# LayerNorm output split into f16 halves by tokens and transposed by DMA instead of by TensorE

### What does this kernel compute?

```python
x = x + LN(attention(LN(x)))      # cosformer: linear attention, 16 heads of 16, relu on q and k
x = x + LN(ffn(LN(x)))            # 256 -> 1024 -> 1024 -> 256, weights of +1 and -1 by booleans

def ffn(x):
    h = concatenate([x, -x], axis=-1)
    h = relu(s0 * (h @ w0)) * 2
    h = relu(s1 * (h @ w1)) * 2
    return s2 * (h @ w2)
```

### What was edited?

ScalarE now copies all of the normalized rows `ob` (SBUF, by tokens) to `xk_hi` in f16 and VectorE writes the rest to `xk_lo`, each in one instruction of 128x1024 elements. The SP queue then issues, once both are there, the first quarter of the store of `x1n`, 16 transposing transfers of 128x128 f16 from SBUF to SBUF (`xk_hi` to `x2_hi`, `xk_lo` to `x2_lo`), and the rest of the store. The first layer waits for all 16. TensorE's transposes of these rows are gone.

```diff
--- before.py
+++ after.py
@@ -54,6 +54,7 @@
 G = 4
 GW = E // G
 PW = 2 * HD
+X2 = 16 * 2 * KE * T
 NP = E // PW
 VW = PW + 1
 EPS_DEN = 1e-4
@@ -130,6 +131,8 @@
         ob = sb("ob", [P, T, E])
         k_sum = sb("k_sum", [P, KE, 2, 1])
         raw = qsc[0][:].rearrange("p s h c -> p (s h) c")
+        xk_hi = sb("xk_hi", [P, T, E], F16)
+        xk_lo = sb("xk_lo", [P, T, E], F16)
         x2_hi = sb("x2_hi", [P, KE, CH], F16)
         x2_lo = sb("x2_lo", [P, KE, CH], F16)
         h1_hi = sb("h1_hi", [P, KF, CH], F16)
@@ -229,9 +232,9 @@
         s_x1n = sem("x1n_ready")
         s_x1 = sem("x1_stored")
         s_xn2 = sem("xn2_ready")
-        s_x2p = sem("x2_in_psum")
-        s_x2h = sem("x2_hi_ready")
-        s_x2l = sem("x2_lo_ready")
+        s_xkh = sem("xk_hi_ready")
+        s_xkl = sem("xk_lo_ready")
+        s_x2 = sem("x2_transposed")
 
         s_hp = sem("h_in_psum")
         s_hh = sem("h_hi_ready")
@@ -280,13 +283,20 @@
             def load_xr(c):
                 src = pick(x_c, c)
                 if not isinstance(c, int) or c > 0:
-                    sp.wait_ge(s_x1, c * 16)
+                    sp.wait_ge(s_x1, c * 32)
                 sp.dma_start(x1n[:].rearrange("p t e -> p (t e)"), src).then_inc(s_xr, 16)
 
             def store_x1(c):
                 dst = pick(out_c, c)
-                sp.wait_ge(s_xn2, c * T + T)
-                sp.dma_start(dst, x1n[:].rearrange("p t e -> p (t e)")).then_inc(s_x1, 16)
+                x1 = x1n[:].rearrange("p t e -> p (t e)")
+                sp.wait_ge(s_xkl, c + 1)
+                sp.dma_start(dst[:, 0:E], x1[:, 0:E]).then_inc(s_x1, 16)
+                for src, dst2 in ((xk_hi, x2_hi), (xk_lo, x2_lo)):
+                    for h in range(KE):
+                        for t in range(T):
+                            sp.dma_start(dst2[:, h, t * P:(t + 1) * P], src[:, t, h * P:(h + 1) * P],
+                                         transpose=True).then_inc(s_x2, 16)
+                sp.dma_start(dst[:, E:T * E], x1[:, E:T * E]).then_inc(s_x1, 16)
 
             sp.dma_start(xa[:].rearrange("p t e -> p (t e)"), x_c[0]).then_inc(s_xa, 16)
             sp.dma_start(ident[:], ident_d).then_inc(s_ident, 16)
@@ -426,13 +436,6 @@
                     if t % 2:
                         last.then_inc(s_op, 1)
 
-            def transpose_x2(c):
-                pe.wait_ge(s_xn2, c * T + T)
-                for h in range(KE):
-                    for t in range(T):
-                        last = nc.tensor.transpose(wp[h][:, t * P:(t + 1) * P], ob[:, t, h * P:(h + 1) * P], ident[:])
-                    last.then_inc(s_x2p, 1)
-
             def hidden(f, n, w, hi, lo, kn, then=lambda: None):
 
                 j = n % KF
@@ -452,7 +455,7 @@
                 last.then_inc(s_hp, 1)
 
             def layer0(f):
-                pe.wait_ge(s_x2l, f * KE + KE)
+                pe.wait_ge(s_x2, f * X2 + X2)
                 for j in range(KF):
                     hidden(f, j, w0, x2_hi, x2_lo, KE)
 
@@ -521,10 +524,9 @@
             scaled(1)
             attend(1)
             pe.wait_ge(s_den, 8)
-            transpose_x2(0)
             pe.wait_ge(s_kv, NB * T + 3)
             pe.wait_ge(s_ffw, 6)
-            pe.wait_ge(s_x2l, KE)
+            pe.wait_ge(s_x2, X2)
             hidden(0, 0, w0, x2_hi, x2_lo, KE)
             pe.wait_ge(s_kv, (NB + 1) * T)
             for n in range(1, 8):
@@ -565,12 +567,11 @@
             pe.wait_ge(s_att, 3 * KE)
             layer2(0, 0)
             pe.wait_ge(s_kv, (NB + 3) * T)
-            transpose_x2(1)
             sum_kv(NB + 2, 1)
             sum_kv(NB + 2, 2)
             layer2(0, 1)
             pe.wait_ge(s_hl, 2 * KF - 1)
-            pe.wait_ge(s_x2l, 2 * KE)
+            pe.wait_ge(s_x2, 2 * X2)
             hidden(1, 0, w0, x2_hi, x2_lo, KE)
             project_q(NB + 2)
             layer2(0, 2)
@@ -609,12 +610,10 @@
                 layer1(f, 5)
                 sum_kv(a, 2)
                 pe.wait_ge(s_kv, a * T + T)
-                transpose_x2(c)
                 layer1(f, 6)
                 sum_kv(a, 3)
                 if last:
                     close_acc()
-                pe.wait_ge(s_x2l, c * KE + KE)
                 project_q(a)
                 layer1(f, 7)
                 pe.wait_ge(s_att, c * KE + 2 * KE)
@@ -719,9 +717,9 @@
                 nc.scalar.activation(att_hi[:, k, :], att[:, k, :], ACT.Copy).then_inc(s_ath, 1)
 
             def split_x2(c):
-                for h in range(KE):
-                    act.wait_ge(s_x2p, c * KE + h + 1)
-                    nc.scalar.activation(x2_hi[:, h, :], wp[h][:], ACT.Copy).then_inc(s_x2h, 1)
+                act.wait_ge(s_xn2, c * T + T)
+                after(act, s_x2, c * X2)
+                nc.scalar.activation(xk_hi[:], ob[:], ACT.Copy).then_inc(s_xkh, 1)
 
             def hidden(f, n):
                 act.wait_ge(s_hp, f * 2 * KF + n + 1)
@@ -1032,7 +1030,7 @@
                                         ALU.subtract).then_inc(s_atl, 1)
 
             def bias_o(c):
-                after(dve, s_x2p, c * KE)
+                after(dve, s_xkh, c)
                 for i in range(2):
                     dve.wait_ge(s_op, c * 2 + i + 1)
                     nc.vector.tensor_tensor(
@@ -1050,10 +1048,8 @@
                 variance(ln_2, c)
 
             def split_x2(c):
-                for h in range(KE):
-                    dve.wait_ge(s_x2h, c * KE + h + 1)
-                    nc.vector.tensor_tensor(x2_lo[:, h, :], wp[h][:], x2_hi[:, h, :], ALU.subtract
-                                            ).then_inc(s_x2l, 1)
+                dve.wait_ge(s_xkh, c + 1)
+                nc.vector.tensor_tensor(xk_lo[:], ob[:], xk_hi[:], ALU.subtract).then_inc(s_xkl, 1)
 
             def hidden(f, n):
                 dve.wait_ge(s_hh, f * 2 * KF + n + 1)
@@ -1323,7 +1319,7 @@
 
             def add_fo(f):
                 dst = pick(out_c, f)
-                pool.wait_ge(s_x1, f * 16 + 16)
+                pool.wait_ge(s_x1, f * 32 + 32)
                 pool.wait_ge(s_fo, f * T + 2 * T)
                 pool.dma_start(dst, fo[:].rearrange("p t e -> p (t e)"), accum_op=ALU.add).then_inc(s_free, 16)
```

### What did one profiled run look like?

How to read it: one execution, slowest core, us unless ns; L and a number is a source line. 1 busy time by engine, 2 the same in 40 slices (tenths; PEclk the granted TensorE clock), 3 DMA queues, 4 the chain that set the end, 5 groups by cost and what they waited for, 6 DMA issues and landing times.

```text
span 1013.1 us, 18419 instructions
## 1 busy us (share of the span) xinstructions
PE 965.7 (95%) x6897; PEld 569.5 (56%) x6897; DVE 662.7 (65%) x1416; ACT 424.2 (42%) x837; POOL 102.4 (10%) x125
## 2 busy tenths in 40 slices
PE   9999749899999999999999999999999999999995
PEld 8777434565565656556564545464646464555543
DVE  5778886667858576685847675858585757575231
ACT  5666543354534434453433434333343333434231
POOL 1101110202002020200202020202020201101000
PEclk9999969999999999999999999999999999999998
DMA  7111101021030212103011111120302121111011
GB/s 216 64 41 62 63 22 63 1 85 22 6 99 0 83 21 83 21 4 78 3 63 22 63 21 62 21 68 15 81 15 70 36 47 41 21 42 21 21 22 21
DMA packets 16434, 45.79 MB, mean 45 GB/s; under 512 B 3472, under 2 KB 5776, under 8 KB 16400
## 3 DMA queue, kind: packets, MB, share of 16 engines
q1 hardware_dynamic: 14096, 36.95, 10.9%
q0 software_dynamic: 2304, 8.39, 5.3%
HBM read 28.56 MB, written 16.78 MB: 45 GB/s over the span
## 4 chain that ended last, share of the span: by engine, by line
PE 79%; DVE 10%; issue 5%; ACT 5%; DMA 0%; ACTq 0%; POOLq 0%; DVEq 0%
PE ffp L343 44%; PE wp L343 17%; PE yp L343 11%; PE yp L413 3%; DVE att L1022 2%; DVE att L1017 2%; PE wp L433 2%; ACT xn L689 1%; PE acc L382 1%; DVE ln_stats L909 1%; ACT v_f L713 1%; DVE h_lo L904 1%; ACT q_all L704 1%; DVE att L1027 1%; PE wp L413 1%
## 5 line engine op out<-in xcount | busy, mean ns | idle before, releaser
L343 PE MATMUL ffp<-h_hi,w 128*128 128x512 f16 x1024 | 389.8, 381 | 7.2 <-DVE h_lo L904 7.2
L343 PE MATMUL ffp<-h_lo,w 128*128 128x512 f16 x1024 | 389.1, 380 | 0.0
L904 DVE SCALAR_TENSOR_TENSOR h_lo<-ffp,h_hi 128x512 f16<-128x512 f32 x192 | 130.6, 683 | 218.0 <-ACT h_hi L729 217.9
L729 ACT ACTIVATE h_hi<-ffp 128x512 f16<-128x512 f32 x192 | 113.9, 593 | 276.2 <-PE ffp L343 276.2
L343 PEld LDWEIGHTS ffp<-h_hi,w 128*128 128x128 f16 x1024 | 100.2, 98 | 144.5 <-DVE h_lo L904 25.1
L343 PEld LDWEIGHTS ffp<-h_lo,w 128*128 128x128 f16 x1024 | 100.4, 98 | 111.6 <-issue 1.1
L343 PE MATMUL yp<-w,h_hi 128*128 128x256 f16 x512 | 114.0, 273 | 0.3 <-DVE h_lo L904 0.3
L343 PE MATMUL yp<-w,h_lo 128*128 128x256 f16 x512 | 113.9, 272 | 0.0
L1022 DVE RECIPROCAL att<-att 128x512 f32<-128x512 f32 x32 | 107.2, 3351 | 0.4
L1328 POOL DMA_DIRECT2D out<-fo x16 | 14.3, 892 | 618.8 <-ACT fo L735 618.8
L713 ACT ACTIVATE v_f<-kv,pos_cols 128x264 f32<-128x264 f32 x128 | 58.2, 510 | 30.3 <-DVE kv L957 29.6
(11 more groups left out here) (138 smaller groups left out, 1427.9 us busy)
## 6 DMA issues: line engine op xcount, KB each, us to landing
xa<-x SPq DMA_DIRECT2D x16, 512.0 KB, 3.4
pos_rows<-pos_rows_in SPq DMA_DIRECT2D x16, 512.0 KB, 4.6
x1n<-x SPq DMA_DIRECT2D x16, 512.0 KB, 3.3
out<-x1n SPq DMA_DIRECT2D x16, 512.0 KB, 5.1
out<-fo POOLq DMA_DIRECT2D x16, 512.0 KB, 5.3
h_hi<-k SPq DMA_DIRECT2D x2, 512.0 KB, 6.9
qsc<-wkv_t SPq DMA_DIRECT2D x1, 512.0 KB, 5.2
h_lo<-k SPq DMA_DIRECT2D x1, 512.0 KB, 4.5
```

The lines of the kernel that those rows point to most:

```text
L343: return nc.tensor.matmul(dst, lhs, rhs, start=start, stop=stop)
L729: nc.scalar.activation(dst, hidden_bank(n)[:], ACT.Relu).then_inc(s_hh, 1)
L904: return nc.vector.scalar_tensor_tensor(out=dst, in0=src, scalar=scalar, in1=hi, op0=sign_op, op1=ALU.subtract)
```

### How fast was the old version?

| what | before |
|---|---|
| median of three runs | 1011.75 us (1011.26 to 1014.27) |
| profiled execution: its own time, its span | 1014.85 us, 1013.1 us |
| TensorE matmul busy | 965.7 us, 95% |
| TensorE weight load busy | 569.5 us, 56% |
| VectorE busy | 662.7 us, 65% |
| ScalarE busy | 424.2 us, 42% |
| GpSimd busy | 102.4 us, 10% |
| chain that ended last | PE 79%, DVE 10%, issue 5%, ACT 5% |
| x1n<-x, 512 KB, from issue to landing | 3.3 us |
| out<-x1n, 512 KB, from issue to landing | 5.1 us |
| granted clock of TensorE, mean | 0.985 of full speed |

### Faster or slower?

Slower: a run takes 22.8% more time than it did.

| | before | after |
|---|---|---|
| median | 1013.01 us (1011.26 to 1014.42) | 1244.28 us (1242.49 to 1244.62) |
| span of the profiled execution | 1013.1 us | 1242.6 us |
| TensorE busy | 965.7 us | 981.0 us |
| granted clock of TensorE, mean | 0.985 | 0.903 |

The kernel after takes 1.2279 times as long, with a 95% interval of 1.2259 to 1.2299: 231 us more.

A forecast was written before the change was run, and what follows sets the result against it. TensorE was taken to bound the kernel. 1011.75 us plus 139 us of net waits (transpose gain already deducted) plus 32 us of half clock gave 1183 us, lowered to 1175 us as some chunks may hide a little; range 1040 to 1310 us.

The forecast's parts named there:

- The direction and the place of the wait: Slower, chance 0.88: TensorE waits at each chunk's first layer for transfers issued serially on the SP queue.
- 16 waits of 9.8 us: Before each chunk's first layer: last transfer issued at 822.6, landing 825.9, against TensorE ready at 816.1; net 139 us.
- The price of a transposing issue: On the SP queue: 1.0 us per transposing transfer, estimated as twice the plain step since short elements must be placed.
- The base: The plain step on the SP queue: transfers issued back to back step by about 0.5 us.
- The landing: End of each chunk's transfer chain: a transfer lands 3.3 us after its issue, read from plain transfers.
- The gain on TensorE: 128 transposes taken from TensorE save 17.8 us in all, 1.1 us for each of 16 chunks.
- The clock: After each chunk's wait TensorE loses 2 us to half clock, 32 us in all.
- The forecast's way to a faster kernel: All transfers land in the 8.5 us before the first layer, keeping the whole 17.8 us: 994 us; chance of faster 0.08.

### Why was the prediction right?

**Main cause.** The change puts sixteen transposing transfers, issued one behind another on one queue, ahead of each chunk's first layer. Each occupies the queue for 1.26 us, and moving less does not shorten that: with 32 source rows in place of 128 in each transfer the kernel took 1243.39 us (one run), the same as the 1244.28 us of the change. With eight transfers a chunk in place of sixteen it took 1058.48 us. That is 20 us of issuing a chunk, and TensorE has 9.3 us of other work from the first issue on in a typical chunk. It stands still for 12.1 us there and for 223.0 us in all. With the sixteen transfers alone taken out (the first layer reading the untransposed halves) the kernel took 1007.28 us. The 237.3 us of span between the two are made up of two parts: TensorE idles 208.9 us more for its operands (223.0 us for the transfers against 14.1 us for the split in chunk 0), and its busy time is 28.6 us longer (981.0 against 952.4 us), which is the half clock after the waits.

**The direction and the place of the wait held.** The forecast was slower, 1175 us with a range of 1040 to 1310 us, by a wait of TensorE at the first layer for a serial chain of issues on the SP queue. 1244.28 us lies inside, with 231 us of loss where 163 us were forecast. The trace shows the wait at that product and no other long one: the next kind, for the low half `h_lo` of a hidden layer, adds up to 11.1 us. What was off is the sizes: the forecast has 16 waits of 9.8 us, 157 us, and the trace has 223.0 us. Of the 66 us between them, 26 are chunk 0, 11 are chunk 1, and 29 are 2 us more in each of the other fourteen.

**The price of a transposing issue was too low: 1.0 us forecast, 1.26 us measured.** The estimate was twice a plain step of 0.5 us, read from the loads at the start, on the ground that short elements have to be placed. No run bears out that ground, as a quarter of the elements took the same time; so the factor came out right by luck: plain copies in the same place step by 0.63 us. The base was low, for those loads stepped by 0.5 us; why a copy from SBUF to SBUF takes longer to issue was not measured. Fifteen steps of 0.26 us more are 4 us a chunk. The Trainium skill, VectorE: DVE Perf Modes, section "The three transpose paths", gives 1309 ns for a 128x128 bf16 transposition by DMA and 390 ns by TensorE. The DMA figure is near the measured step of 1.26 us, which was for f16; an estimate by it, 16 x 1.309 us, puts the chain at 20.9 us. For TensorE the trace shows less, and for f32: eight transposes in a row advanced it by 0.87 us.

**The landing was too high: 3.3 us forecast, from a load of 512 KB, 2.3 us measured.** That took back 1 us a chunk. TensorE also arrived later than forecast, 9.3 us after the first issue where 8.5 us were counted. So the forecast wait of 9.8 us became 12.1 us in a typical chunk of the later stage, and 12.4 us in the earlier one, which the forecast had put at the same.

**Chunks 0 and 1 were counted like the others, and are not like them.** In chunk 0 TensorE has nothing else to do, so no part of the chain is hidden: its wait is 36.0 us (14.1 us of it stands without transfers too, until the rows are split), and its first layer starts at 172.31 us in place of 150.62 us, 21.7 us later, where 8.7 us were counted. In chunk 1 only 1.2 us of other work are left after the first transposing issue, and the wait is 21.2 us.

**The gain on TensorE was too high: 17.8 us forecast, 6 to 8 us kept.** With the transfers left out, the kernel was only 6.1 us faster than before (ratio 0.9941, 0.9925 to 0.9958), or 7.8 us by the spans of the two profiled executions (1005.3 and 1013.1 us). The busy time of the transposes was partly a cover: in the later stage eight of them, busy for 1.04 us, advanced TensorE by 0.87 us in front of a product that waits for VectorE, which is held by a reciprocal of 3.35 us. Without them TensorE waits there for 0.49 us, and the period of a chunk falls from 48.67 to 48.45 us, by 0.22 us in place of the 1.1 us forecast. In the earlier stage it falls by 0.92 us. In chunk 0 nothing is gained: the first layer starts at 150.65 us without transposes and transfers, and started at 150.62 us with the transposes.

**The clock was well sized, in part by luck.** After chunk 0's long wait in the kernel before, TensorE ran at half clock for 8 us, which the forecast took to have lost 4 us; it was busy for 6.3 of these 8 us, so they lost some 3 us. Half of 4 us was then counted for each chunk, 32 us in all, and no row stood behind the halving. Measured, TensorE's busy time is 28.6 us longer with the transfers than without. After the wait of 12.1 us that ended at 1005.24 us TensorE was granted 1.2 GHz for about 3 us, its products 0.42 us apart in place of 0.215 us. The Trainium skill, TensorE: Matmul & The Clock Gate, section "Part 1: The HAM clock gate (the "warmup" mystery)", says that the array runs at half rate when TensorE has been idle and at full rate once it is busy again; the trace agrees, with a granted clock of 0.70 over the 12.2 us of this wait, 0.55 in the 3.2 us after it and 1.00 in the 3.6 us from there on.

**The forecast's way to a faster kernel did not come.** It asked that all transfers land within 8.5 us. Even plain copies in the same places need more: 15 x 0.63 us from the first issue to the last and 1.9 us to land, 11.4 us. With them the kernel took 1063.67 us, slower than before.

### What carries over to other kernels?

A transposition moved from TensorE to DMA was priced here by the number of transfers times the time that one holds its queue, 1.26 us for 128x128 f16 elements and no less for 32x128, against 0.11 us for one 128x128 f32 transpose on TensorE (eight in 0.87 us). Compare that chain with the work that the waiting engine still has from the first issue on, here 9.3 us; eight transfers left waits of only about 2 us in a typical chunk, sixteen left 12 us, and after each of the long waits TensorE ran at half clock for some microseconds. Look at the first chunks by themselves: there nothing, or only 1.2 us, hid the chain. And before the busy time of removed work is booked as a gain, look at the instruction behind it: if that waits for another engine, the removed work was a cover, and here this took most of the gain in the later stage.

### What did the runs show of the hardware?

- A transposing transfer of f16 from SBUF to SBUF holds the SP queue for 1.26 us with 128 source rows of 128 elements and 1.25 us with 32. A plain copy of the same 128x128 f16 holds it for 0.63 us. The transposing transfers land 2.3 us after their issue, the plain copies 1.9 us.
- In this chain the issues set the rate, not the movement: 32 KB in 1.26 us is 26 GB/s, and the DMA engines were 12% busy during the chain. The Trainium skill, Advanced Engine Details and Errata, section "X-Bar Transpose (TRN2)", says that transposing DMAs are as fast as regular ones, with 350 to 400 GB/s expected. At this size the measurements differ: half the rate of plain copies, and 26 GB/s. No run here has larger transfers, and none issues them from a second queue.
- What within the issue takes the 1.26 us was not measured.
